# One PE loop of two tiles, fed from a GpSimd-filled stage, its first three units taken twice in the first pass

**Profiler page.** How to read it: one execution, slowest core, us unless ns; L and a number is a source line. 1 busy time by engine, 2 the same in 40 slices (tenths; PEclk the granted TensorE clock), 3 DMA queues, 4 the chain that set the end, 5 groups by cost and what they waited for, 6 DMA issues and landing times.

```text
span 147.5 us, 5826 instructions
## 1 busy us (share of the span) xinstructions
PE 124.9 (85%) x2584; PEld 115.3 (78%) x2584; DVE 74.3 (50%) x179; ACT 69.7 (47%) x152; POOL 8.2 (6%) x18
## 2 busy tenths in 40 slices
PE   0899594967587999999998999999998999999640
PEld 0898594956576899989997899999987999999540
DVE  4144634327163646656563663746556566563540
ACT  3153370633353715565647337375565265644420
POOL 3000000000000033000000060000000400000000
PEclk9999999999999999999999999999999999999998
DMA  5999999999999999999999999999999999999965
GB/s 143 398 436 440 417 424 417 432 431 357 427 424 427 409 430 418 424 426 436 424 416 431 420 420 424 414 436 420 435 420 427 420 416 389 417 410 420 431 265 199
DMA packets 6633, 59.63 MB, mean 404 GB/s; under 512 B 961, under 2 KB 1497, under 8 KB 2784
## 3 DMA queue, kind: packets, MB, share of 16 engines
q1 hardware_dynamic: 5712, 57.34, 93.4%
q0 software_dynamic: 912, 2.16, 3.9%
HBM read 28.31 MB, written 31.19 MB: 403 GB/s over the span
## 4 chain that ended last, share of the span: by engine, by line
PE 81%; issue 7%; ACT 3%; DVE 3%; DMA 2%; DVEq 0%
PE gram_ps L216 38%; PE tr_ps L192 35%; PE tr_ps L232 8%; DMA tile_x<-in_x_dram 2%; DVE pairs L316 2%; ACT gram L299 1%; ACT xT L270 1%; ACT gram L294 1%; DVE gram L282 0%; ACT gram L278 0%; DVEq L47 0%; DVEq L309 0%
## 5 line engine op out<-in xcount | busy, mean ns | idle before, releaser
L192 PE MATMUL tr_ps<-ident,tile_x 128*128 128x128 f32 x432 | 56.8, 285 | 9.1 <-issue 4.5
L216 PE MATMUL gram_ps<-xT 128*53 128x52 f32 x2048 | 57.9, 214 | 5.6 <-issue 5.5
L216 PEld LDWEIGHTS gram_ps<-xT 128*53 128x53 f32 x2048 | 53.5, 129 | 11.2 <-issue 10.8
L192 PEld LDWEIGHTS tr_ps<-ident,tile_x 128*128 128x128 f32 x432 | 49.3, 146 | 11.4 <-issue 9.9
L270 ACT COPY xT<-tr_ps 128x512 f32<-128x512 f32 x64 | 39.3, 640 | 38.6 <-PE tr_ps L192 38.0
L270 DVE COPY xT<-tr_ps 128x384 f32<-128x384 f32 x64 | 34.6, 558 | 37.5 <-PE tr_ps L192 35.0
L294 DVE COPY gram<-gram_ps 117x416 f32<-117x416 f32 x16 | 9.5, 592 | 22.3 <-PE gram_ps L216 22.3
L299 DVE COPY gram<-gram_ps 26x416 f32<-26x416 f32 x32 | 18.7, 584 | 0.8
L294 ACT COPY gram<-gram_ps 117x416 f32<-117x416 f32 x15 | 7.6, 505 | 22.0 <-PE gram_ps L216 22.0
L232 PE MATMUL tr_ps<-ident,gram 117*128 117x117 f32 x104 | 14.0, 285 | 2.5 <-DVE gram L282 1.3
L232 PEld LDWEIGHTS tr_ps<-ident,gram 117*128 117x128 f32 x104 | 12.6, 207 | 4.0 <-DVE pairs L316 1.5
(11 more groups left out here) (5 smaller groups left out, 0.6 us busy)
## 6 DMA issues: line engine op xcount, KB each, us to landing
out_dram<-tile_x SPq DMA_DIRECT2D x16, 1728.0 KB, 34.4
tile_x<-in_x_dram SPq DMA_DIRECT2D x14, 1728.0 KB, 18.4
out_dram<-pairs POOLq DMA_DIRECT2D x3, 658.1 KB, 12.3
tile_x<-in_x_dram SPq DMA_DIRECT2D x3, 448.0 KB, 4.2
tile_x<-in_x_dram SPq DMA_DIRECT2D x1, 896.0 KB, 7.5
tile_x<-in_x_dram SPq DMA_DIRECT2D x1, 832.0 KB, 9.0
out_dram<-pairs SPq DMA_DIRECT2D x1, 702.0 KB, 4.3
tile_x<-in_x_dram SPq DMA_DIRECT2D x1, 384.0 KB, 5.7
```

Source lines behind the costliest of these rows:

```text
L192: last = nc.tensor.transpose(tr_ps[fill % 2][:, half, f - f0, :], tile_x[slot][:, f, :], ident[:])
L216: last = nc.tensor.matmul(gram_ps[g][HALF_ROW * h:HALF_ROW * h + half_rows, q, 0:half_cols], two.rearrange("p b f -> p (b f)")[:, 1:HALF * ...
```

**Old kernel.**

- time, median of 3 runs: 149.49 us (149.03 to 151.63)
- time of the profiled execution: 149.34 us
- its span: 147.5 us
- PE busy: 124.9 us (85%)
- DVE busy: 74.3 us (50%)
- ACT busy: 69.7 us (47%)
- POOL busy: 8.2 us (6%)
- DMA traffic: 59.63 MB, mean 404 GB/s
- mean granted TensorE clock: 0.996
- chain that ended last: PE 81%, issue 7%, ACT 3%, DVE 3%, DMA 2%

**Computes.**

```python
def _L0_rec_ref(embeddings):
    NUM_FEATURES = 27
    _TRIU_I, _TRIU_J = np.triu_indices(NUM_FEATURES, k=1)
    B = embeddings.shape[0]
    interactions = jnp.einsum('bfd,bgd->bfg', embeddings, embeddings)
    flat_interactions = interactions[:, _TRIU_I, _TRIU_J]
    flat_embeddings = embeddings.reshape(B, -1)
    return jnp.concatenate([flat_embeddings, flat_interactions], axis=1)
```

**Change tried.** Tiles 2 to 15 are copied by GpSimd, half by half, from their slot into one buffer `stage`, and TensorE transposes them from there, so one set of transposes serves every slot; tile 1 is transposed from its slot, in a branch of its own. GpSimd may overwrite a half of `stage` when TensorE has transposed the same half of the tile before. TensorE's loop body now has two tiles (`m` 0 and 1) and runs eight times (`i` over supers, `h` over halves of a super); `turn` stands in it once, taken where `h == 0` and `i > 0`. Three of the four units of the body stand in a further loop `w`, which runs twice in the first pass and once in the others; in its first trip in the first pass, branches take tile 0's transposes in place of the units. SyncE reloads a slot once its tile is stored and staged. GpSimd stores a super's pairs between the two halves of a staged tile.

```diff
--- before.py
+++ after.py
@@ -53,6 +53,8 @@
 
         ident = sb("ident", [P, P])
         tile_x = [sb(f"tile_x{s}", [P, feats, dim]) for s in range(slots)]
+        stage = sb("stage", [P, feats, dim])
         xT = [sb(f"xT{s}", [P, P, feats]) for s in range(2)]
         gram = sb("gram", [used, SUPER * groups, firsts])
         pairs = [sb(f"pairs{s}", [P, GROUP, n_pairs]) for s in range(2)]
@@ -64,9 +66,10 @@
         ident_zero = sem("ident_zero")
         consts_ready = sem("consts_ready")
         tile0_part = [sem(f"tile0_part{u}") for u in range(units)]
-        tile1_half = sem("tile1_half")
+        tile1_half = [sem(f"tile1_half{h}") for h in range(2)]
         x_loaded = [sem(f"x_loaded{s}") for s in range(slots)]
+        staged = [sem(f"staged{h}") for h in range(2)]
         x_stored = [sem(f"x_stored{s}") for s in range(slots)]
         tr_filled = sem("tr_filled")
         tr_copied = [sem(f"tr_copied{s}") for s in range(2)]
@@ -105,6 +108,16 @@
         def rows(ap, t):
             return ap[bass.ds(t * P, P)]
 
+        def wait_tile(eng, t, h):
+            if t == 0:
+                for u in range(per_half * h, per_half * (h + 1)):
+                    eng.wait_ge(tile0_part[u], 16)
+            elif t == 1:
+                eng.wait_ge(tile1_half[h], 16)
+            else:
+                eng.wait_ge(x_loaded[t % slots], 16 * (t // slots + (1 if t % slots > 1 else 0)))
         def pairs_out(s):
             dst = out[bass.ds(s * P * SUPER, P * SUPER)].rearrange("(t b) n -> t b n", b=GROUP)
             return dst[:, :, flat:flat + n_pairs]
@@ -116,30 +129,35 @@
             def load(t):
                 sp.dma_start(tile_x[t % slots][:], rows(x, t)).then_inc(x_loaded[t % slots], 16)
 
+            def wait_loaded(t):
+                wait_tile(sp, t, 0)
+                if t < 2:
+                    wait_tile(sp, t, 1)
             def store(t):
-                if t == 0:
-                    for u in range(units):
-                        sp.wait_ge(tile0_part[u], 16)
-                else:
-                    sp.wait_ge(x_loaded[t % slots], 16 * (t // slots) + (0 if t % slots == 0 else 16))
-                    if t == 1:
-                        sp.wait_ge(tile1_half, 16)
+                wait_loaded(t)
                 dst = rows(out, t)[:, 0:flat].rearrange("p (f d) -> p f d", f=feats)
                 sp.dma_start(dst, tile_x[t % slots][:]).then_inc(x_stored[t % slots], 16)
 
             for u in range(units):
                 f0, f1 = tr_cut[u], tr_cut[u + 1]
                 sp.dma_start(tile_x[0][:, f0:f1, :], x[0:P, f0:f1, :]).then_inc(tile0_part[u], 16)
-            for h, landed in enumerate((x_loaded[1], tile1_half)):
+            for h in range(2):
                 f0, f1 = half_cut[h], half_cut[h + 1]
-                sp.dma_start(tile_x[1][:, f0:f1, :], x[P:2 * P, f0:f1, :]).then_inc(landed, 16)
+                sp.dma_start(tile_x[1][:, f0:f1, :], x[P:2 * P, f0:f1, :]).then_inc(tile1_half[h], 16)
             for t in range(2, slots):
                 load(t)
             for t0 in range(0, tiles - slots, SUPER):
-                for t in range(t0, t0 + SUPER):
+                run = range(t0, t0 + SUPER)
+                for t in run:
                     store(t)
-                for t in range(t0, t0 + SUPER):
-                    sp.wait_ge(tr_filled, filled(tr_fill(t, units - 1)))
+                for t in run:
+                    if t < 2:
+                        sp.wait_ge(tr_filled, filled(tr_fill(t, units - 1)))
+                    else:
+                        for h in range(2):
+                            sp.wait_ge(staged[h], t - 1)
                     sp.wait_ge(x_stored[t % slots], 16 * (t // slots + 1))
                     load(t + slots)
             for t in range(tiles - slots, tiles):
@@ -170,7 +188,16 @@
 
 
             most = P - P // 16
-            for s in range(supers - 1):
+            def stage_half(t, h):
+                wait_tile(pool, t, h)
+                if t >= 3:
+                    pool.wait_ge(tr_filled, filled(tr_fill(t - 1, per_half * (h + 1) - 1)))
+                f0, f1 = half_cut[h], half_cut[h + 1]
+                nc.gpsimd.tensor_copy(stage[:, f0:f1, :], tile_x[t % slots][:, f0:f1, :]).then_inc(staged[h], 1)
+            def store_super(s):
                 steer(2 * s, FIRST_ENGINE)
                 for u in (units - 2, units - 1):
                     wait_fill_copied(pool, turn_fill(s, u))
@@ -178,87 +205,111 @@
                 steer(2 * s + 1, 9 - FIRST_ENGINE)
                 store_pairs(s, most, P)
 
+            for t in range(2, tiles):
+                stage_half(t, 0)
+                s, at = divmod(t - 2, SUPER)
+                if s >= 1 and at == 0:
+                    store_super(s - 1)
+                stage_half(t, 1)
         @block.tensor
         def _(pe):
-            def wait_slot_free(fill, i=0):
-                pe.wait_ge(tr_copied[fill % 2], fills * i + 2 * (fill // 2))
-            def transpose_unit(slot, u, fill, i=0):
+            def wait_slot_free(fill, before=0):
+                pe.wait_ge(tr_copied[fill % 2], before + 2 * (fill // 2))
+            def transpose_unit(src, u, fill, before=0):
                 if fill >= 2:
-                    wait_slot_free(fill, i)
+                    wait_slot_free(fill, before)
                 for half, (f0, f1) in enumerate(halves(u)):
                     for f in range(f0, f1):
-                        last = nc.tensor.transpose(tr_ps[fill % 2][:, half, f - f0, :], tile_x[slot][:, f, :], ident[:])
+                        last = nc.tensor.transpose(tr_ps[fill % 2][:, half, f - f0, :], src[:, f, :], ident[:])
                 last.then_inc(tr_filled, 1)
 
-            def transpose_next(slot, m, g, r, i):
-                if g == 0:
-                    pe.wait_ge(x_loaded[slot], 16 if slot == 0 else 16 * r + 16)
-                elif slot == 1:
-                    pe.wait_ge(tile1_half, 16)
+            def transpose_half(src, m, g, i, h):
                 for u in (2 * g, 2 * g + 1):
-                    transpose_unit(slot, u, units + pass_fill(m, u), i)
-            def gram_products(m, g, i):
+                    later = 12 if m == 0 and g == 0 else 8
+                    transpose_unit(src, u, units + pass_fill(m, u), fills * i + later * h)
+            def transpose_next(m, g, i, h):
+                pe.wait_ge(staged[g], SUPER * i + 2 * h + m)
+                transpose_half(stage, m, g, i, h)
+            def gram_products(m, g, i, h):
                 if g == 0:
 
                     for u in (units - 2, units - 1):
                         fill = (units + pass_fill(m - 1, u)) if m > 0 else u
-                        pe.wait_ge(tr_copied[fill % 2], fills * i + 2 * (fill // 2 + 1))
-                pe.wait_ge(gram_copied[g], SUPER * i + m + 1)
+                        pe.wait_ge(tr_copied[fill % 2], fills * i + (8 if m > 0 else 12) * h + 2 * (fill // 2 + 1))
+                pe.wait_ge(gram_copied[g], SUPER * i + 2 * h + m + 1)
                 for q in range(gram_unit):
                     b0 = (g * gram_unit + q) * GROUP
-                    for h in range(GROUP // HALF):
-                        two = xT[m % 2][:, b0 + HALF * h:b0 + HALF * (h + 1), :]
-                        last = nc.tensor.matmul(gram_ps[g][HALF_ROW * h:HALF_ROW * h + half_rows, q, 0:half_cols],
+                    for n in range(GROUP // HALF):
+                        two = xT[m][:, b0 + HALF * n:b0 + HALF * (n + 1), :]
+                        last = nc.tensor.matmul(gram_ps[g][HALF_ROW * n:HALF_ROW * n + half_rows, q, 0:half_cols],
                                                 two.rearrange("p b f -> p (b f)")[:, 1:HALF * feats],
                                                 two[:, :, 0:firsts], start=True, stop=True)
                 last.then_inc(gram_filled, 1)
 
-            def turn(first_fill, i, s, last=False):
+            def turn(first_fill, before, copied_tiles, last=False):
                 for g in range(gram_units):
                     if last and g == gram_units - 1:
                         pe.wait_ge(last_copied, 2)
-                        continue
-                    pe.wait_ge(gram_copied[g], SUPER * s + SUPER + 1)
+                    else:
+                        pe.wait_ge(gram_copied[g], copied_tiles + 1)
                 for u in range(units):
                     fill = first_fill + u
-                    wait_slot_free(fill, i)
+                    wait_slot_free(fill, before)
                     for f in range(turn_cut[u], turn_cut[u + 1]):
                         n = f - turn_cut[u]
-                        last = nc.tensor.transpose(tr_ps[fill % 2][:, n // 4, n % 4, 0:used], gram[0:used, :, f],
-                                                   ident[0:used, 0:used])
-                    last.then_inc(tr_filled, 1)
-            pe.wait_ge(consts_ready, 1)
-            for u in range(units):
```

(58 more changed lines are left out.)

**Estimate beforehand.** TensorE's chain was taken as the bound: late instructions fall from 10.0 to some 2 us, pass starts add about 2, TensorE gains 5 to 6, some 3 reach the end; span 147.5 to about 144.5, time 146.5 us, range 144.0 to 149.8.

**Outcome.** Change in run time: +1.9%.

The changed kernel took 152.32 us (152.25 to 152.34, 4 runs) against 149.74 us (149.03 to 151.63, 4 runs) for the kernel before. The run of 151.63 us was a slow one and is left out of the comparison: without it the median before is 149.49 us, the changed kernel is slower by 2.8 us, and the ratio is 1.0187, 95% interval 1.0155 to 1.022. Whether it is slower by more than 2% the interval leaves open. The profiled execution had a span of 150.5 us against 147.5 us, at a granted TensorE clock of 0.993.

What follows compares the result with a forecast made beforehand.

Steps and rivals of the forecast that it cites:

- PE's chain set the pace and the end: Where the change acts: the end hangs on TensorE's chain, about 6.6 us a tile, DMA engines running beside it almost without a gap.
- 10.0 us of gaps as late instructions: TensorE gaps with nothing waited for, nearly all in the first 50 us, read as instructions arriving late: 10.0 us together.
- some 2 us to stay: Late instructions expected to remain on TensorE once the loop body has about half the instructions: some 2 us.
- 0.64 us from one gap of the old kernel: The short TensorE gap at a pass's start, at 78.67 us, taken as the price of every pass start.
- about 2 us more: Added TensorE gaps at pass starts, coming eight times instead of four: about 2 us against the gain.
- the 5.0 and 7.8 us: GpSimd's copy time per tile, at VectorE's rate or GpSimd's own 288 ns for 128 elements; the first fits into 6.6 us.
- The strongest way to the other side: GpSimd copies at the second rate, the one stage buffer paces TensorE: about 156 us; slower by over 2% had chance 0.12.
- 3 us of PE's gain: At the end, an earlier TensorE fills the gap before the last pair store: some 3 us of its 5 to 6.
- run out: DMA engines move over 400 GB/s until about 141 us, when tile stores end; only then comes the last pair store's gap.

Runs made afterwards that it cites:

- copies of one feature: The changed kernel, but GpSimd copies only one feature of each half tile into the stage, the rest holding ones; 153.77 us, ratio 1.0269.
- four-tile body: The changed kernel with loop h written out, so i runs four times over four tiles; without w 152.08 us, with w 153.48 us.
- one-row stores: The changed kernel, but each of GpSimd's six pair stores writes one row of its piece, 2.1 MB less traffic; 152.11 us, ratio 1.0155.

**Why the prediction was wrong.**

**The outcome and its main cause.** The prediction was 146.5 us, 3 us faster; the changed kernel took 152.3 us, 2.8 us slower, above the range. The main cause is the time that PE loses at the start of each pass of two tiles. The gap is 1.02 to 1.07 us when one loop steps and 1.37 to 1.40 us when two do, 8.3 us in seven places, where the kernel before lost 1.4 us in three. PE's last turn ended 3.2 us later (145.4 against 142.1 us) and the last pair store, which needs it, was issued 3.2 us later. That this chain holds the end was shown by cutting 2.1 MB of stores out of the changed kernel: it still took 152.1 us. With the inner loop `w` taken out of that lighter kernel, it took 148.5 us: 3.6 us came from that loop. But the DMA engines stood close behind PE. In the changed kernel the last of them finished the tile stores at 147.1 us, 2.1 us later than before, and where nothing else held the last pair store it landed about 2 us after that point. By this estimate, with the DMA engines as they ran, shorter gaps alone could have brought the end forward by 0.9 us at most (from 150.0 to 149.1 us); and with `w` taken out and all stores in place, the kernel took 152.8 us, no less. The second cause, DMA engines that finish later than before, is told in the last paragraph of this part and stays in part open.

**What bounded the kernel.** The prediction had PE's chain set the pace and the end of the kernel before. That was right as far as it went, but it was not the only limit: the last tile store had landed 2.0 us before the last pair store, the same distance as in the runs in which the DMA engines alone held the end (1.9 to 2.0 us), so both limits stood together.

**Late code.** The prediction read 10.0 us of gaps as late instructions and expected some 2 us to stay. Of the 10.0 us, 1.4 us were the three pass starts themselves and 0.2 us a gap near the end; 8.4 us were late code. All of it went, and the instruction queue moved 3 blocks in place of 6. With the loop `w`, whose first trip walks through tile 0, taken out of the changed kernel, 2.6 us came back. The Trainium skill ("Runtime: NRT & Kernel Launch", section "Instruction fetch mechanics") says that an engine's code is fetched in blocks of 16 KiB by a queue of its own; the trace agrees, with 0.10 MB in 6 packets.

**The failed step: the gap at a pass's start.** The prediction took 0.64 us from one gap of the old kernel and let it come eight times instead of four, "about 2 us more". It comes seven times instead of three, and it was 6.8 us more. The body had become another: the old pass start stepped one loop (0.34 and 0.46 us) or two (0.64 us), the new one steps one or two and enters `w` besides. The runs price each: entering `w` costs 0.5 to 0.6 us (1.02 against 0.44 us, 1.37 against 0.89, 0.80 against 0.28) and each further loop level 0.3 to 0.6 us. A gap should have been priced by what is in it, and multiplied by its new contents. The conditions inside the units were left out of the sum: the second unit of a pass, behind two of them, starts 0.19 to 0.23 us late, and with `w` and its condition taken out that gap is gone; the third unit, also behind two, starts 0.08 us late. The Trainium skill ("Advanced Engine Details and Errata", section "Control Flow Timing") puts a branch at about 51 ns and a compare-and-branch at about 108 ns. No row here records a branch by itself; the gap of 0.19 to 0.23 us is in keeping with two such compare-and-branches (an estimate of 0.22 us by the skill's figure), the 0.08 us of the third unit is less.

**The start.** It was left out as well. PE reached tile 2 earlier, since no late code held it, and then waited 1.5 us for the copy to the stage; it also waited 1.6 us more for tiles 0 and 1. With copies of one feature the stage wait was 0.5 us and PE's end 1.2 us earlier. Why tile 1 landed later was not tested; the waits for tiles 0 and 1 were 5.2 to 6.0 us in the four kernels with `w`, 4.4 to 5.1 us in the five without it, and 4.4 us before.

**The stage's pace.** That the stage buffer would not pace TensorE was right: 3.26 us for a tile, against the 5.0 and 7.8 us between which the prediction had weighed. The strongest way to the other side, a stage that paces PE at 156 us, was the wrong one: the kernel became slower by its control flow.

**How much of a faster PE reaches the end.** This step failed too. The prediction let 3 us of PE's gain through, because the tile stores "run out" at about 141 us. That reading took a mean over 16 engines for all of them. In the kernel before, the first engine landed the last tile store at 141.6 us, the last one at 145.0 us, and the last pair store followed at 147.0 us. Where the DMA engines alone held the end, the last pair store also landed 1.9 to 2.0 us after the last tile store. By this reading a faster PE alone had next to nothing to gain. The runs bear it out from the other side: without `w`, PE ended 4 us earlier than in the changed kernel and the time was 152.8 us, no shorter; with a four-tile body PE ended as in the kernel before, and the time was 152.1 us. In these two, GpSimd's second pair store had moved forward, to run beside tile stores, and the last engine landed tile 7's store 3.4 to 3.6 us later than before. With the first two pair stores issued two tiles later, the kernel without `w` took 150.9 in place of 152.8 us; the four-tile body took 151.4 in place of 152.1 us, a difference within the noise. So the place of the pair stores matters, by 1.9 us in one kernel. That stores running beside stores stretch each other's packets is not shown. Of the packets of 13,824 bytes that started between 84 and 95 us, 23 took over 0.75 us in each of these two kernels and none in the kernel before; with the pair stores moved away from there, 11 and 9 still did, and in the kernel before a later pair store ran beside tile stores with only one such packet. The cause inside the DMA engines or the memory stays open, and part of the last engine's delay is there in every kernel.

**What to carry to other kernels.**

Code that arrives late costs a loop body once; a loop level costs every pass. Before shortening a body, list what PE's sequencer does at each pass start, one item per loop entered or stepped and per condition, price each from a gap in the trace, and multiply by the new number of passes. When the DMA engines are busy throughout, read the last engine's landing and not the mean rate before granting any gain to another engine, and ask which transfer an earlier engine will start among which others.

**What the runs showed of the hardware.**

- GpSimd copied 128x1792 float32 from SBUF to SBUF in 1,682 ns, 0.94 ns an element of a partition, steadily beside a VectorE that was 49% busy; VectorE's own copies out of PSUM stayed at 560 ns for 384 elements (558 before).
- Loops of one or two trips are not free on PE: entering one more at a pass start cost 0.5 to 0.6 us of idle time, and a further level that steps 0.3 to 0.6 us, although 64 products (1.71 us) stood ahead of it.
- In the four-tile bodies the granted TensorE clock fell after the wait for tile 12. In the one without `w`, PE sat idle for 3.43 us and then took 2.41 us for 14 transposes that take 1.75 us elsewhere, and 2.67 us for 64 products that take 1.78:

```profile
95.81 1.78 PE L253 MATMUL gram_ps<-xT 128*53 128x52 f32 x64
101.02 2.41 PE L228 MATMUL tr_ps<-ident,stage 128*128 128x128 f32 x14 [3.43 <-POOL stage L198]
103.36 2.67 PE L253 MATMUL gram_ps<-xT 128*53 128x52 f32 x64
```

  The page's clock row has one slice at 0.5 there, which is 1.2 GHz for that slice:

```profile
PEclk9999999999999999999999999995999999999995
```

  With an idle time of 2.51 us at the same place, in the kernel without w, the 14 transposes took 1.74 us, as at full clock. The length of the idle time just before does not settle it: in the last turn of two other kernels (the changed one with one-row stores; the one without `w`, stores late) 13 transposes took 2.80 and 2.71 us, against 1.75 us elsewhere, with 1.26 us idle before the 13 ahead of them.
